# A sparse two-layer graph attention kernel: VectorE's round starts at another place, and TensorE and ScalarE follow

### What does this kernel compute?

```python
def _L0_gnn_ref(qs, ks, HpGraph_e_k):
    scores = jnp.einsum('nd,md->nm', qs, ks)
    scores = jax.nn.leaky_relu(scores, negative_slope=0.2)
    scores = jnp.where(HpGraph_e_k > 0, scores, NEG_BIG)
    attn = jax.nn.softmax(scores, axis=1)
    return jnp.einsum('nm,md->nd', attn, ks)

def _L1_gnn_ref(h, adj, W, a):            # H = 4 heads of 32
    Wh = (h @ W).reshape(N, H, D)
    s_src = jnp.einsum('nhd,hd->nh', Wh, a[0, :, :D])
    s_dst = jnp.einsum('nhd,hd->nh', Wh, a[0, :, D:])
    e = s_src[:, None, :] + s_dst[None, :, :]
    e = jnp.where(e >= 0, e, 0.2 * e)
    e = jnp.where(adj[:, :, None] > 0, e, NEG_INF)
    attention = jax.nn.softmax(e, axis=1)
    return jax.nn.elu(jnp.einsum('ijh,jhd->ihd', attention, Wh).reshape(N, H * D))

x = _layernorm(x + _L0_gnn_ref(x, L0_gnn_ks, adj), axis=-1)
x = _layernorm(x + _L1_gnn_ref(x, adj, L1_gnn_W, L1_gnn_a), axis=-1)
```

### What was edited?

VectorE's step is written anew as `turn(t)`. It begins with the unpacking of the codes of tile t + 1 and with its lists, in which the first 4 dots of tile t are interleaved. The spill products of tile t - 1 follow (before, they came behind the unpacking of tile t + 1, and ahead of its lists), then half of the scan of tile t + 2, the maxima of t - 1, the other half, the spill probabilities of t - 1, the map of t + 1, and the sort of t + 2 with 7 dots of tile t. The gathers of a tile now signal in three groups (4, 7 and 3 slots for 7 and 7), and the chain gather stands ahead of slot 5 for slot 4. TensorE packs in one piece, ahead of `back`, and makes the ends and maps of tile t + 1 at the end of its turn. On ScalarE the copy of x1 comes ahead of the softmax.

```diff
 
 P = 128
 PRIMARY = 14
-EARLY = 7
+EARLY = 4
+MIDDLE = 11
 SLOTS = 40
 SPILL = SLOTS - PRIMARY
 PART = PRIMARY // 2
...
 BLOCKS = OWN + 2
 GATHERS = PRIMARY + OWN + 1
 CHAIN = GATHERS - 1
-CHAIN_AT = 4
+CHAIN_AT = 5
 RING = 4
 KEEP = 8
 EXTRA = 8
...
                     pool.wait_ge(part_weighed, t - 1)
                 pool.sem_inc(settled, 1)
                 for s in range(PRIMARY):
+                    if s == EARLY and t >= 2:
+                        pool.wait_ge(weighted, t - 1)
+                        pool.sem_inc(settled, 1)
                     if s == CHAIN_AT and t >= 1:
-                        if t >= 2:
-                            pool.wait_ge(weighted, t - 1)
-                            pool.sem_inc(settled, 1)
                         chain(t, b, idx_all[:, t, CHAIN:CHAIN + 1])
                     pool.indirect_dma_start(
                         out=keys[:, b, s, 0:D], out_offset=None, in_=ks,
                         in_offset=bass.IndirectOffsetOnAxis(ap=idx_all[:, t, s:s + 1], axis=0)
-                    ).then_inc(early_gathered[b] if s < EARLY else late_gathered[b], 16)
+                    ).then_inc((early_gathered if s < EARLY else middle_gathered if s < MIDDLE else late_gathered)[b], 16)
                 if t == 0:
                     chain(t, b, idx_all[:, t, CHAIN:CHAIN + 1])
                 for s in range(PRIMARY, PRIMARY + OWN):
...
                     act.wait_ge(y_ready, t)
                 act.wait_ge(prob_ready, t + 1)
                 for s in range(PRIMARY):
-                    if s == PART and between is not None:
+                    if s == EARLY and between is not None:
                         keep_wh(*between)
                     done = act.activation(weighed[:, s, :], keys[:, b, s, 0:D], ACT.Copy, scale=prob[:, b, 0, s:s + 1])
-                    if s == PART - 1:
+                    if s == EARLY - 1:
                         done.then_inc(part_weighed, 1)
                 act.wait_ge(pf_done, t + 1)
                 for c in range(BLOCKS):
...
                     copy_map(t, half, b)
                 if end:
                     root(t - 2, half - 1, b)
+                if end:
+                    keep_x1(t - 2, half - 1, b)
                 if attend:
                     softmax(t - 1, half - 1 + b, 1 - b)
-                if end:
-                    keep_x1(t - 2, half - 1, b)
 
             act.wait_ge(consts, 1)
             first_hits()
...
                 link(nc.vector.tensor_reduce(w_ext[:, D + k * H:D + (k + 1) * H], wa, AX, ALU.add))
             nc.vector.memset(step_end[:, :], 0.0).then_inc(w_ready, 1)
 
-            def candidates(t, half, b):
-
-                dve.wait_ge(packed, t + 1)
-                dve.sem_inc(settled, 1)
-                for c in range(NCH):
+            def candidates(t, c0=0, c1=NCH):
+
+                if c0 == 0:
+                    dve.wait_ge(packed, t + 1)
+                    dve.sem_inc(settled, 1)
+                for c in range(c0, c1):
                     at_c = c * CHUNK % 512
                     last = nc.vector.max(cand[:, 8 * c:8 * c + 8], ps_code[c * CHUNK // 512][:, at_c:at_c + CHUNK])
-                last.then_inc(cand_done, 1)
+                if c1 == NCH:
+                    last.then_inc(cand_done, 1)
 
             def largest(dst, src, between=None):
 
...
                         between(i)
                     dve.wait_ge(dve_chain, written)
 
-            def sort_codes(t, half, b, prev=None):
+            def sort_codes(t, prev=None):
 
                 dve.wait_ge(cand_done, t + 1)
                 dve.sem_inc(settled, 1)
                 if prev is None:
                     largest(codes[:, :], cand[:, :])
                 else:
-                    late_gathers(*prev)
+                    middle_gathers(*prev)
                     largest(codes[:, :], cand[:, :],
-                            lambda i: dot(EARLY + i - 1, prev[0], prev[2]) if 1 <= i < PRIMARY - EARLY - 2 else None)
+                            lambda i: dot(EARLY + i, prev[0], prev[2]) if i < MIDDLE - EARLY else None)
 
             def split_codes():
 
...
                 dve.wait_ge(x_in[b], half * 16 + 16)
                 dve.sem_inc(settled, 1)
 
+            def middle_gathers(t, half, b):
+                dve.wait_ge(middle_gathered[b], half * (16 * (MIDDLE - EARLY)) + 16 * (MIDDLE - EARLY))
+                dve.sem_inc(settled, 1)
+
             def late_gathers(t, half, b):
-                dve.wait_ge(late_gathered[b], half * (16 * (PRIMARY - EARLY)) + 16 * (PRIMARY - EARLY))
+                dve.wait_ge(late_gathered[b], half * (16 * (PRIMARY - MIDDLE)) + 16 * (PRIMARY - MIDDLE))
                 dve.sem_inc(settled, 1)
 
             def dot(s, t, b):
 
-                if s >= 4:
+                if s >= 4 and dot_written[s - 4] > 0:
                     dve.wait_ge(dve_chain, dot_written[s - 4])
                 nc.vector.scalar_tensor_tensor(prod[:, s % 4, :], keys[:, b, s, 0:D], 1.0, at(x_sb, t), ALU.mult,
                                                ALU.mult, accum_out=score[:, b, s:s + 1]).then_inc(dve_chain, 1)
...
                 nc.vector.tensor_scalar(x1[:, b, :], z[:, b, :], mv[:, b, 0:1], rstd[:, b, :], ALU.subtract,
                                         ALU.mult).then_inc(x1_ready, 1)
 
-            def step(t, half, b, lst=True, end=True):
-                prev, last = (t - 1, half - 1 + b, 1 - b), (t - 2, half - 1, b)
-                more = t < TILES - 1
-                if lst:
-                    lists(t, half, b, prev)
-                else:
-                    early_gathers(*prev)
+            def of(t):
+                return (t, t // 2, t % 2)
+
+            def turn(t):
+
+                here, ahead = t < TILES, t + 1 < TILES
+                if ahead:
+                    split_codes()
+                    found_cols((t + 1) % 2)
+                if t >= 2:
+                    norm_a(*of(t - 2))
+                if ahead:
+                    lists(*of(t + 1), of(t))
+                elif here:
+                    early_gathers(*of(t))
                     for s in range(EARLY):
-                        dot(s, t - 1, 1 - b)
-                if end:
-                    spill_prob(*last)
-                if more:
-                    candidates(t + 1, half + b, 1 - b)
-                if lst:
-                    spill_map(t, half, b)
-                if more:
-                    sort_codes(t + 1, half + b, 1 - b, prev)
-                else:
-                    late_gathers(*prev)
-                    for s in range(EARLY, PRIMARY - 3):
-                        dot(s, t - 1, 1 - b)
-                dot(PRIMARY - 3, t - 1, 1 - b)
-                if lst:
-                    spill_idx(t, half, b, lambda s: dot(s, t - 1, 1 - b))
-                else:
-                    dot(PRIMARY - 2, t - 1, 1 - b)
-                    dot(PRIMARY - 1, t - 1, 1 - b)
-                if more:
-                    split_codes()
-                    found_cols(1 - b)
-                else:
-                    dve.wait_ge(dve_chain, count[0])
-                mask_primary(*prev)
-                if end:
-                    norm_a(*last)
-                spill_dots(*prev)
-                if end:
-                    norm_b(*last)
-                maxima(*prev)
+                        dot(s, t, t % 2)
+                if t >= 2:
+                    norm_b(*of(t - 2))
+                if t >= 1:
+                    mask_primary(*of(t - 1))
+                    spill_dots(*of(t - 1))
+                if t + 2 < TILES:
+                    candidates(t + 2, 0, NCH // 2)
+                if t >= 1:
+                    maxima(*of(t - 1))
+                if t + 2 < TILES:
+                    candidates(t + 2, NCH // 2, NCH)
+                if 1 <= t < TILES:
+                    spill_prob(*of(t - 1))
+                if ahead:
+                    spill_map(*of(t + 1))
+                if t + 2 < TILES:
+                    sort_codes(t + 2, of(t))
+                elif here:
+                    middle_gathers(*of(t))
+                    for s in range(EARLY, MIDDLE):
+                        dot(s, t, t % 2)
+                if here:
+                    late_gathers(*of(t))
+                    dot(MIDDLE, t, t % 2)
+                if ahead:
+                    spill_idx(*of(t + 1), lambda s: dot(s, t, t % 2))
+                elif here:
+                    dot(PRIMARY - 2, t, t % 2)
+                    dot(PRIMARY - 1, t, t % 2)
 
             restart_chain()
-            candidates(0, 0, 0)
-            sort_codes(0, 0, 0)
+            candidates(0)
+            sort_codes(0)
             split_codes()
             found_cols(0)
-            lists(0, 0, 0)
-            spill_map(0, 0, 0)
-            spill_idx(0, 0, 0, lambda s: None)
-            link(nc.vector.memset(step_end[:, :], 0.0))
-            restart_chain()
-            candidates(1, 0, 1)
```

(67 more changed lines are left out.)

### What does the profiler show before the change?

One profiled execution on the slowest core, in us unless ns is written; L12 is line 12 of the kernel. 1 busy time (PEld: TensorE's weight loads), 2 busy tenths in 40 slices (PEclk: granted clock), 3 DMA queues, 4 the chain that ended last, 5 costly groups with the idle time before them and its releaser, 6 DMA issues.

```text
span 3066.3 us, 40345 instructions
## 1 busy us (share of the span) xinstructions
PE 1836.2 (60%) x9988; PEld 1564.9 (51%) x10050; DVE 1849.1 (60%) x10858; ACT 1052.7 (34%) x2247; POOL 2094.5 (68%) x2187
## 2 busy tenths in 40 slices
PE   4777877777777777777775344444444444444444
PEld 2565666555655555565664343444444443444444
DVE  4776767777776777777783445454545445454544
ACT  4555555555656565656552000000000000000000
POOL 3666666666666666666674777777777777777775
PEclk7777777777778787777786666666666666666666
DMA  8556565555555555565631222222222222222222
GB/s 321 215 193 240 202 225 213 216 213 214 214 215 212 215 214 215 214 225 214 229 111 38 57 56 57 56 57 56 56 57 57 56 57 57 56 57 56 57 56 46
DMA packets 116483, 427.63 MB, mean 139 GB/s; under 512 B 40032, under 2 KB 64864, under 8 KB 99712
## 3 DMA queue, kind: packets, MB, share of 16 engines
q1 hardware_dynamic: 46656, 281.37, 23.8%
q0 software_dynamic: 69696, 145.11, 19.3%
HBM read 417.79 MB, written 8.52 MB: 139 GB/s over the span
## 4 chain that ended last, share of the span: by engine, by line
DVE 28%; POOL 27%; DMA 15%; issue 14%; PE 13%; ACT 1%; DVEq 0%; SPq 0%; POOLq 0%; ACTq 0%
POOL keys L589 20%; DMA keys<-in_L_gnn_ks_dram,idx_all 12%; DVE cand L804 4%; DVE prod L962 4%; PE ps_code L1263 4%; PE ps_y L1464 3%; POOL keys L584 3%; DVE cand L814 2%; DVE codes L812 2%; PE ps_score L1306 2%; POOL keys L546 2%; DMA keys<-wh_rows,idx_all 2%; POOL weighed L571 1%; DMA adj_sb<-in_adj_dram 1%; DVE keys L1157 1%
## 5 line engine op out<-in xcount | busy, mean ns | idle before, releaser
L546 POOL DMA_INDIRECT keys<-in_L_gnn_ks_dram,idx_all x896 | 860.6, 960 | 364.4 <-issue 255.9
L589 POOL DMA_INDIRECT keys<-wh_rows,idx_all x896 | 862.7, 963 | 273.2 <-issue 267.1
L1464 PE MATMUL ps_y<-keys,ident 128*128 128x128 f32 x1764 | 345.3, 384 | 328.0 <-DVE weighed L1187 328.0
L1464 PEld LDWEIGHTS ps_y<-keys,ident 128*128 128x128 f32 x1764 | 333.4, 295 | 343.9 <-DVE weighed L1187 177.9
L607 ACT ACTIVATE hit<-adj_sb 128x8192 bf16<-128x8192 int32 x63 | 442.3, 7021 | 25.8 <-DMA adj_sb<-in_adj_dram 25.8
L1439 PE MATMUL ps_score<-prob,to_spill 128*128 128x104 f32 x512 | 130.3, 435 | 436.1 <-ACT prob L715 436.1
L1137 DVE TENSOR_TENSOR e<-keys,src_all 128x56 f32<-128x56 f32 x64 | 16.0, 251 | 568.5 <-DMA keys<-wh_rows,idx_all 568.5
L1439 PEld LDWEIGHTS ps_score<-prob,to_spill 128*128 128x128 f32 x512 | 114.0, 328 | 447.1 <-ACT prob L715 447.1
L1354 PEld LDWEIGHTS ps_y<-weighed,ident 128*128 128x128 f32 x1764 | 306.3, 273 | 3.2 <-ACT weighed L672 3.2
L1354 PE MATMUL ps_y<-weighed,ident 128*128 128x128 f32 x1764 | 305.3, 354 | 2.9 <-ACT weighed L672 2.9
L711 ACT ACTIVATE to_row<-ps_toT 128x512 f32<-128x512 f32 x64 | 38.3, 598 | 747.0 <-PE ps_toT L1341 747.0
(11 more groups left out here) (175 smaller groups left out, 3881.8 us busy)
## 6 DMA issues: line engine op xcount, KB each, us to landing
adj_sb<-in_adj_dram SPq DMA_DIRECT2D x126, 2048.0 KB
keys<-in_L_gnn_ks_dram,idx_all POOLq DMA_INDIRECT x1088, 2.6
keys<-wh_rows,idx_all POOLq DMA_INDIRECT x1024, 2.6
wh_rows<-wh_sb SPq DMA_DIRECT2D x64, 66.0 KB
adj_sb<-in_adj_dram SPq DMA_DIRECT2D x4, 1024.0 KB, 9.1
x_sb<-in_x_dram SPq DMA_DIRECT2D x64, 64.0 KB
out_dram<-x SPq DMA_DIRECT2D x64, 64.0 KB, 1.5
weighed<-wh_rows,idx_all POOLq DMA_INDIRECT x64, 2.7
```

Of the source, the lines that this page charges most:

```text
L546: pool.indirect_dma_start(out=keys[:, b, s, 0:D], out_offset=None, in_=ks, in_offset=bass.IndirectOffsetOnAxis(ap=idx_all[:, t, s:s + 1], ...
L589: pool.indirect_dma_start(out=keys[:, b, s, :], out_offset=None, in_=wh_dram, in_offset=bass.IndirectOffsetOnAxis(ap=idx_all[:, t, s:s + 1 ...
L1464: mm(ps_y[:, 0:D], ident[:, :], keys[:, b, s, 0:D], start=(s == 0), stop=False)
```

### How fast was the old version?

| | |
|---|---|
| time, median of three runs | 3060.16 us |
| the profiled execution, its own time | 3068.07 us |
| its span | 3066.3 us |
| PE busy | 1836.2 us (60%) |
| DVE busy | 1849.1 us (60%) |
| ACT busy | 1052.7 us (34%) |
| POOL busy | 2094.5 us (68%) |
| chain that ended last | DVE 28%, POOL 27%, DMA 15%, issue 14%, PE 13% |
| mean granted TensorE clock, share of full speed | 0.714 |

### Faster or slower?

Change in run time: -5.1%.

The kernel takes 2905.64 us (median of four runs, 2901.78 to 2910.36) against 3061.39 us before, a ratio of 0.9493 (95% interval 0.9476 to 0.951): 156 us less. The profiled execution has a span of 2899.9 us.

The account below looks back on a forecast made before the run. Bounds: GpSimd's gathers, 21.2 us a tile, and a ScalarE loop, 21.0 to 23.1 us. Of 3.7 us waits 2.5 go, 0.6 return: 25.2 to 23.3 us over 61 tiles, 116 us off 3060, 2945 us, range 2895 to 3040.

Parts of the forecast that it names:

- lists and dots, put between the chain gather's index and the products that need it: VectorE, first pass: unpacking, lists, four dots and a normalisation go between index and spill products, whose wait was 70.4 us.
- 3.7 us a tile of waits for gathered rows: VectorE, first pass: 78.5 us before lists plus 70.4 us before spill products; some 2.5 us go, about 0.6 us return.
- four early gathers in place of seven: VectorE's wait before the lists, 78.5 us, gets shorter too with 4 early gathers for 7; no separate size given.
- a new loop of exponent, weighing, hits, pack, return and maxima: Through ScalarE, newly closed: 3.3 us return to exponent's end, 12.9 weighing to pack, 4.8 pack; 21.0 us a tile.
- the middle case: TensorE's pack: half its 20 matmuls run at 0.45 us each instead of 0.24, making the ScalarE loop 23.1 us.
- GpSimd's floor of 21.2 us a tile: GpSimd issues 17 gathers a tile at 1.25 us each, 21.2 us, a bound on the first-pass round.
- The feared way to the other side: Scores' return behind a pack all at 0.45 us a matmul (9.0 us): 0.5 us over today's round, about 3090 us.

### Why was the prediction right, and which steps of it were not?

**The outcome.** 2945 us was forecast, in a range of 2895 to 3040 us, and 2905.64 us was measured. The side and the range held; the gain of 156 us was a third larger than the 116 us forecast. The waits that went are mostly those that it named, but undoing the change in pieces shows that one of its two moves, the products behind the lists, is not where the gain comes from.

**The main cause.** The change took VectorE's waits for others from 6.2 to 3.4 us a tile in the first pass, while its occupied time stayed at about 19 us. Two pieces carry the gain. The smaller first groups of gathers alone, in the old order, brought the kernel from 3061 to 3009.6 us. With them, a VectorE order in which the next tile's lists (and the end of a normalisation) stand between the spill products and the maxima, and the whole scan between the maxima and the spilled probabilities, brought it to 2870.6 us, 139 us more, with TensorE and ScalarE nearly in the old order. In that step the wait for the returned scores went from 1.3 us a tile to none, since VectorE makes lists meanwhile; the wait for the spilled probabilities went from 0.7 us to none, since it scans meanwhile; and the wait for the chain gather fell from 2.9 to 1.4 us, while 0.8 us came back as a wait for TensorE's spill ends. The step was made as one (the chain gather one slot later, buffers released after 4 weighed rows for 7, and TensorE's spilled rows behind the maps went with it), so the share of each piece is read from the waits and not from a run. The rest of the change (products behind the lists, half a scan ahead of the maxima, the new order on TensorE and ScalarE) costs 35 us: 2870.6 us without it, 2905.6 us with it.

**Step: lists and dots, put between the chain gather's index and the products that need it, hide its landing. The wait went, but the gain does not hang on it.** The wait ahead of the products shrank from 1.9 to 0.6 us a tile, and of the 0.6 us hardly any is the gather's (VectorE stands 0.51 us there in any case). But with the products put back ahead of the lists the kernel took 2878.5 us, 27 us less than the change, although it waited 1.8 us a tile for the landing. Lists made ahead of the products have to wait for their own gathers (0.6 us a tile against none), and they push the products, and with them the probabilities, later (1.4 us of waiting against 1.0). What the kernels with the whole gain share is lists ahead of the maxima: with VectorE's old order, lists behind them and the scan behind the probabilities, under the same groups and the same new order on the other engines, the kernel took 3149.1 us.

**Step: of 3.7 us a tile of waits for gathered rows 2.5 go, and 0.6 come back as waits for the pack and for landings. Near in size, one term missing.** The waits ahead of lists and products fell from 3.9 to 1.2 us a tile, 2.7 us. What came back was not a wait for the pack or a landing but for the probabilities, 0.6 to 1.4 us. The missing term is the wait for the returned scores: 44.3 us in 36 tiles before, 4.1 us in 40 after, 1.1 us a tile, which the half scan ahead of the maxima fills. So the waits fell by 2.8 us a tile and the occupied time grew by 0.3: 2.5 us where 1.9 us were expected, and that is the 40 us by which the forecast was too high.

**Step: four early gathers in place of seven make the first wait shorter. Right, and more than a bonus.** With seven gathers in the first group the changed kernel took 3344.8 us, because the lists then wait 6.1 us a tile for two gathers queued behind the chain gather. In the old order the small group was worth 52 us by itself.

**Step: a new loop of exponent, weighing, hits, pack, return and maxima, 21.0 to 23.1 us long, bounds the round. Its size was right at the lower end; it does not bind.** In 39 rounds of the changed kernel it measures 21.1 us of a round of 22.5: 2.5 us from the return to the exponent's end, 14.2 us from the weighing to the pack, 4.3 us of pack and 0.2 us between (3.3, 12.9, 4.8 and none in the sum). The pack ran in 4.3 us in every one of them, never in the 7 us of the middle case, and TensorE then waited for VectorE's products in each, 54.6 us in 40 tiles. ScalarE stood idle 3.2 us a tile (127.0 us in 40 tiles) for the normalised rows alone. GpSimd's floor of 21.2 us a tile stood: it is at 94% of that rate now, and no kernel tried here went below 21.9 us.

**The feared way to the other side, the scores' return held up behind the whole pack at the slow rate, 3090 us: not met.** In the changed kernel TensorE had the pack done and then waited 1.4 us a tile for VectorE's products. But orders that fit badly do cost what was feared, and more: with VectorE's new order and the others' old one the half scan waited 4.8 us a tile for the pack's second half (3256.3 us), and with VectorE's old order and the others' new one the probabilities stood behind the spill ends of a later tile in TensorE's queue (3149.1 us). In the changed kernel, ScalarE's copy of x1 put back behind the softmax cost 116 us (3021.1 us). So the new order on TensorE and ScalarE earns nothing by itself; it goes with the half scan.

**What stays open.** With the products ahead of the lists and the whole scan behind the maxima, the kernel took 2870.6 us under the old order of TensorE and ScalarE and 3036.7 us under the new one. The 166 us are laid to a slower landing of the chain gather, by the timing and the DMA packets in the traces, told in the last section; the adjacency load was not moved alone. By the same timing, part of the 139 us above may be a gather that meets the load less often (it was used 5.4 us after its issue in the one kernel and 4.2 us in the other). And the fastest rounds, 21.9 us, are 0.7 us above GpSimd's 21.2 us while VectorE still waits 2.9 us, so that it was not told which of the two binds there. That GpSimd comes to bind is likely: of the chain of work that ended last, its primary gathers have 3.6% between 400 and 1300 us in the kernel before, 13.1% in the changed one and 25.3% in the fastest.

### What carries over to other kernels?

A wait for another engine's answer is filled by work that does not need it, put between the request and the first use; look for the request and use that frame the wait (here products and maxima), and move only that work. When one in-order queue is turned, read the other queues for instructions that would stand ahead of the answer and wait for something that now comes later: each half of this change lost time when made alone, 83 and 190 us against the kernel before. And before keeping a large reordering, undo its pieces one at a time, since here the products behind the lists cost 27 us of what the others won, and all the rest of the change 8 us more.

### What did the runs show of the hardware that was not expected?

The chain gather, 64 KB, lands fast or slowly by the time at which the load of the next half tile of the adjacency (2048 KB) starts, which SyncE issues some 0.3 us behind the end of ScalarE's `hit`. In the 36 rounds of the kernel before, worked out from the timeline between 400 and 1300 us, 18 had the gather issued 1.7 to 2.2 us ahead of the load, and the products began 2.9 to 4.1 us behind the gather's issue; 18 had it issued 1.2 to 2.1 us behind the load, and they began 6.1 to 7.5 us behind it. One of each, from the timeline of the kernel before (L529 is the chain gather, L458 the load, L980 the first product):

```profile
754.44 0.34 SPq L458 DMA_DIRECT2D adj_sb<-in_adj_dram  x1
756.34 0.95 POOL L529 DMA_INDIRECT keys<-in_L_gnn_ks_dram,idx_all  x1 [3.55 <-DVE idx_all L940]
763.16 0.29 DVE L980 SCALAR_TENSOR_TENSOR prod<-keys,ps_xs 128x128 f32<-128x128 f32 x1 [2.95 <-DMA keys<-in_L_gnn_ks_dram,idx_all]
...
782.84 0.95 POOL L529 DMA_INDIRECT keys<-in_L_gnn_ks_dram,idx_all  x1 [3.05 <-DVE idx_all L940]
784.82 0.34 SPq L458 DMA_DIRECT2D adj_sb<-in_adj_dram  x1
785.69 0.29 DVE L980 SCALAR_TENSOR_TENSOR prod<-keys,ps_xs 128x128 f32<-128x128 f32 x1 [0.30 <-DMA keys<-in_L_gnn_ks_dram,idx_all]
```

The gather issued 1.9 us behind the load is used 6.8 us later, the one issued 2.0 us ahead of it 2.9 us later. The same shows between kernels. With the whole scan behind the maxima and the new order on TensorE and ScalarE, the gather is issued 0.4 us ahead of the load on average, and the products begin 7.0 us behind it; with the old order it is 2.2 us ahead, and they begin 4.2 us behind it. Those 2.8 us are nearly all of the 3.0 us by which the rounds differ (24.9 and 21.9 us by the mean distance of the products). From the timeline of the slower of the two (L531 is the chain gather, L460 the load):

```profile
787.62 0.95 POOL L531 DMA_INDIRECT keys<-in_L_gnn_ks_dram,idx_all  x1 [4.28 <-DVE idx_all L946]
787.96 0.34 SPq L460 DMA_DIRECT2D adj_sb<-in_adj_dram  x1
794.33 0.29 DVE L990 SCALAR_TENSOR_TENSOR prod<-keys,ps_xs 128x128 f32<-128x128 f32 x1 [3.91 <-DMA keys<-in_L_gnn_ks_dram,idx_all]
```

The DMA packets show how. The lines are of this same round of the slower kernel; q1 carries SyncE's loads and q0 GpSimd's gathers (packets, MB, share of 16 engines), and the line of `keys` has the gathers issued. From 790 to 792 us, with no line of q0:

```profile
q1 hardware_dynamic: 47, 0.77, 90.3%
...
keys<-in_L_gnn_ks_dram,idx_all POOLq DMA_INDIRECT x2
```

From 792 to 794 us, and from 794 to 796 us:

```profile
q1 hardware_dynamic: 48, 0.79, 91.9%
q0 software_dynamic: 33, 0.07, 9.0%
...
q0 software_dynamic: 152, 0.32, 46.2%
q1 hardware_dynamic: 32, 0.26, 31.2%
```

The gather was issued at 787.62, and between 788 and 792 us the gathers' queue moved nothing, though GpSimd went on issuing; it caught up when the load thinned out. Averaged over the loads of this kernel between 400 and 1280 us, the gathers moved 2 and 5 KB in the third and in the fourth us behind the load's issue, the loads 350 and 404 KB, though nearly one gather of 64 KB was issued a us; in the eighth us the gathers moved 188 KB. In the changed kernel they moved 4 and 4 KB in the third and fourth us, in the fastest 3 and 4. So gathers stand nearly still through the first part of a load, those of the lists and the primary slots too, and catch up as it ends. Which part of that is the engines' choice between queues is not shown.

The Trainium skill, "DMA: Bandwidth & Descriptors", section "SWDGE vs HWDGE vs iDMA", says that gathers issued by GpSimd and loads issued by SyncE feed different internal queues of the same 16 engines, and that each engine takes turns between them. The traces agree in part: from 792 to 796 us both kinds move side by side. But from 790 to 792 us the load moves 47 packets of some 16 KB each and the gathers none, so turns are not taken packet by packet as the trace records them. The order of the load and of the gather was a side effect of the engines' orders in every run here, and was not set by itself.
